# Layer 1 of an eight-part model: convolution and step sizes moved into the block of the input projection

## The edit

The normalisation n1 no longer transposes (want_T is false), and layer 1 writes its own transposed values into x_T instead of a tile of its own. The seven loads of layer 1's weights are issued by the sync engine inside the block of the RMS normalisation. The projection and the convolution become one block, unrolled: the ssm products come first in each group, ScalarE writes the first tap of a batch straight into hT after the batch's two groups and applies silu there in place to the batch before, and VectorE adds the taps in place, one half of the channels after each of its copies of small products. The copy of xn (staged) is gone. The step sizes are computed after the last group, with ScalarE's two Exp next to each other.

```diff
--- before.py
+++ after.py
@@ -83,7 +83,7 @@
                 pool.wait_ge(done, 5)
 
 
-def layernorm(nc, keep, tag, want_T=True, rms_T=None, scratch=None, arrived=None):
+def layernorm(nc, keep, tag, want_T=True, rms_T=None, scratch=None, arrived=None, loads=()):
 
 
 
@@ -105,6 +105,11 @@
         s3 = stats[:].rearrange("p (t k) -> p t k", k=6)
 
         with nc.Block() as block:
+
+            @block.sync
+            def _(sp):
+                for dst, src, sem in loads:
+                    sp.dma_start(dst, src).then_inc(sem, 16)
 
             @block.vector
             def _(dve):
@@ -1004,29 +1009,27 @@
             s_b = S + PAD
             with ExitStack() as st3:
                 c3 = Core(nc, st3, "l1q")
-                xn = c3.sb("xn", [P, N])
-                layernorm(nc, keep, "l1a", rms_T=xn, scratch=hT[:, 0])
-                staged = c3.sb("staged", [P, 2, GW])
+                xn = keep.x_T
+                loaded = c3.sem("loaded")
+                layernorm(nc, keep, "l1a", rms_T=xn, scratch=hT[:, 0], loads=[
+                    (w_in[:], a["L1_attn_w_in"], loaded), (scale[:], a["L1_attn_norm_scale_col"], loaded),
+                    (w_out[:], a["L1_attn_w_out"].rearrange("(k p) d -> p k d", p=P), loaded),
+                    (conv_w[:].rearrange("p f k -> p (f k)"), a["L1_attn_conv_w_cols"], loaded),
+                    (conv_b[:], a["L1_attn_conv_b_cols"], loaded),
+                    (a_log[:], a["L1_attn_A_log"].rearrange("(o h) -> o h", o=1).broadcast_to([P, H]), loaded),
+                    (dt_bias[:], a["L1_attn_dt_bias"].rearrange("(o h) -> o h", o=1).broadcast_to([P, H]), loaded)])
                 spare = c3.sb("spare", [1, 1])
+                low, soft = c3.sb("low", [P, NT, H]), c3.sb("soft", [P, NT, H])
                 acc = c3.ps("acc", [P, 5, GW])
                 acc_t = c3.ps("acc_t", [P, 2, GW])
-                loaded, scaled, staged_ready = c3.sem("loaded"), c3.sem("scaled"), c3.sem("staged_ready")
-                acc_ready, acc_done = c3.sem("acc_ready"), c3.sem("acc_done")
+                scaled, acc_ready, acc_done = c3.sem("scaled"), c3.sem("acc_ready"), c3.sem("acc_done")
                 tok_ready, tok_done, padded = c3.sem("tok_ready"), c3.sem("tok_done"), c3.sem("padded")
-                JOBS = [("gate", 0), ("gate", 1), ("ssm", 0), ("ssm", 1), ("bc", 0)]
+                begun, tapped, conv_ready, h_ready = c3.sem("begun"), c3.sem("tapped"), c3.sem("conv_ready"), c3.sem("h_ready")
+                chain_sem, low_ready, a_ready = c3.sem("chain"), c3.sem("low_ready"), c3.sem("a_ready")
+                soft_ready, act_chain = c3.sem("soft_ready"), c3.sem("act_chain")
+                JOBS = [("ssm", 0), ("ssm", 1), ("gate", 0), ("gate", 1), ("bc", 0)]
                 J = len(JOBS)
                 with nc.Block() as block:
-
-                    @block.sync
-                    def _(sp):
-                        for dst, src in [(w_in[:], a["L1_attn_w_in"]), (scale[:], a["L1_attn_norm_scale_col"]),
-                                         (w_out[:], a["L1_attn_w_out"].rearrange("(k p) d -> p k d", p=P)),
-                                         (conv_w[:].rearrange("p f k -> p (f k)"), a["L1_attn_conv_w_cols"]),
-                                         (conv_b[:], a["L1_attn_conv_b_cols"]),
-                                         (a_log[:], a["L1_attn_A_log"].rearrange("(o h) -> o h", o=1).broadcast_to([P, H])),
-                                         (dt_bias[:], a["L1_attn_dt_bias"].rearrange("(o h) -> o h", o=1).broadcast_to([P, H]))]:
-                            sp.dma_start(dst, src).then_inc(loaded, 16)
-                        sp.wait_ge(loaded, 16 * 7)
 
                     @block.gpsimd
                     def _(pool):
@@ -1035,74 +1038,109 @@
 
                     @block.tensor
                     def _(pe):
-                        pe.sem_inc(acc_done, 5)
-                        pe.sem_inc(tok_ready, 2)
-                        pe.sem_inc(tok_done, 2)
+                        cols = {"gate": 0, "ssm": O_SSM, "bc": O_B}
                         pe.wait_ge(scaled, 1)
-                        cols = {"gate": 0, "ssm": O_SSM, "bc": O_B}
-                        with pe.Fori(0, B) as b:
-                            for k in range(2):
-                                for i, (kind, f) in enumerate(JOBS):
-                                    n = k * J + i
-                                    pe.wait_ge(acc_done, b * (2 * J) + (n + 1))
-                                    o = cols[kind] + f * P
-                                    nc.tensor.matmul(acc[:, n % 5], w_in[:, o:o + P],
-                                                     xn[:, ds((b * 2 + k) * GW, GW)], start=True, stop=True).then_inc(acc_ready, 1)
-                                pe.wait_ge(staged_ready, b * 2 + (k + 1))
-                                pe.wait_ge(tok_done, b * 2 + (k + 1))
-                                for j in range(TG):
-                                    ins = nc.tensor.matmul(acc_t[:, k, j * TM:(j + 1) * TM], staged[:, k, j * P:(j + 1) * P],
-                                                           w_in[:, O_DT:O_DT + TM], start=True, stop=True)
-                                ins.then_inc(tok_ready, 1)
+                        for g in range(NG):
+                            x = xn[:, g * GW:(g + 1) * GW]
+                            for i, (kind, f) in enumerate(JOBS):
+                                n = g * J + i
+                                if n >= 5:
+                                    pe.wait_ge(acc_done, n - 4)
+                                o = cols[kind] + f * P
+                                nc.tensor.matmul(acc[:, n % 5], w_in[:, o:o + P], x, start=True, stop=True).then_inc(acc_ready, 1)
+                            if g >= 2:
+                                pe.wait_ge(tok_done, g - 1)
+                            for j in range(TG):
+                                ins = nc.tensor.matmul(acc_t[:, g % 2, j * TM:(j + 1) * TM], x[:, j * P:(j + 1) * P],
+                                                       w_in[:, O_DT:O_DT + TM], start=True, stop=True)
+                            ins.then_inc(tok_ready, 1)
 
                     @block.scalar
                     def _(act):
                         bring_table(nc, keep, spare, ACT.Silu)
-                        with act.Fori(0, B) as b:
+                        act.wait_ge(loaded, 16 * 7)
+                        act.wait_ge(padded, 1)
+
+                        def take(g):
+                            b, k = divmod(g, 2)
+                            here = slice(g * GW, (g + 1) * GW)
+                            for i, (kind, f) in enumerate(JOBS):
+                                n = g * J + i
+                                act.wait_ge(acc_ready, n + 1)
+                                src = acc[:, n % 5]
+                                if kind == "gate":
+                                    ins = nc.scalar.activation(gate[:, f, here], src, ACT.Silu)
+                                elif kind == "ssm":
+                                    at = b * s_b + PAD + k * GW
+                                    ins = nc.scalar.copy(ssm[:, f, at:at + GW], src)
+                                else:
+                                    nc.scalar.copy(bT[:, here], src[0:DS])
+                                    ins = nc.scalar.copy(cT[:, here], src[DS:2 * DS])
+                                ins.then_inc(acc_done, 1)
+
+                        def begin(b):
+
+                            act.wait_ge(acc_done, (b * 2 + 1) * J + 2)
+                            for f in range(F2):
+                                at = b * s_b + K - 1
+                                nc.scalar.activation(hT[:, f, b * S:(b + 1) * S], ssm[:, f, at:at + S], ACT.Copy,
+                                                     scale=conv_w[:, f, K - 1:K]).then_inc(begun, 1)
+
+                        def light(b):
+                            for f in range(F2):
+                                act.wait_ge(conv_ready, b * F2 + (f + 1))
+                                h = hT[:, f, b * S:(b + 1) * S]
+                                nc.scalar.activation(h, h, ACT.Silu, bias=conv_b[:, f:f + 1]).then_inc(h_ready, 1)
+
+                        for b in range(B):
                             for k in range(2):
-                                for i, (kind, f) in enumerate(JOBS):
-                                    n = k * J + i
-                                    act.wait_ge(acc_ready, b * (2 * J) + (n + 1))
-                                    here = ds((b * 2 + k) * GW, GW)
-                                    src = acc[:, n % 5]
-                                    if kind == "gate":
-                                        ins = nc.scalar.activation(gate[:, f, here], src, ACT.Silu)
-                                    elif kind == "ssm":
```

(110 more changed lines are left out.)

## What the kernel has to compute

```python
def _mamba_fwd(x, norm_scale, w_in, conv_weight, conv_bias, A_log, dt_bias, w_out):
    xn = x * rsqrt(mean(x * x, -1) + EPS) * norm_scale        # N_EMBD = 128
    proj = xn @ w_in                                          # 128 -> 644 columns
    gate, ssm_in = proj[..., :256], proj[..., 256:512]        # D_INNER = 256
    dt_raw = proj[..., 512:516]                               # 4 heads
    B, C = proj[..., 516:580], proj[..., 580:644]             # D_STATE = 64
    xp = pad(ssm_in, 3 steps ahead of each sequence)          # D_CONV = 4
    conv = conv_bias + sum(conv_weight[k] * xp[:, k:k + T, :] for k in range(4))
    h = silu(conv)
    dt = softplus(dt_raw + dt_bias)
    A_bar = exp(-exp(A_log) * dt)
    # states: s_t = A_bar_t * s_(t-1) + B_t * dt_t * h_t ; y_t = C_t . s_t  (per head)
    y = y * silu(gate)
    return x + y @ w_out

x = _layernorm(x + _L0_ffn_ref(x, ...))      # the normalisation ahead ("n1")
x = _layernorm(x + _L1_attn_ref(x, ...))     # the sublayer above
```

## Where the time went without the edit

| | us |
|---|---|
| time, median of 3 (lowest, highest) | 2835.16 (2834.97, 2835.88) |
| the profiled execution's own time, and its span | 2832.26, 2830.5 |
| normalisation n1: first instruction | 1130.75 |
| RMS normalisation of layer 1: first instruction | 1148.70 |
| block of the projection: first instruction | 1166.02 |
| first and last instruction of the projection proper | 1172.36, 1216.75 |
| first tap of the convolution, last silu | 1223.45, 1254.72 |
| first instruction of the scan | 1255.18 |
| ScalarE in one group of the projection: 2 silu of 597 ns, 4 copies of 578 to 586 ns | 3.5 |
| ScalarE in one batch of the convolution: 2 first taps of 1132 ns, 2 silu of 1148 ns | 2.3 + 2.3 |
| VectorE busy between 1190 and 1216 | 4.0 of 26 |

### One profiled run, no edit

How to read it: one execution, slowest core, us unless ns; L and a number is a source line. 1 busy time by engine, 2 the same in 40 slices (tenths; PEclk the granted TensorE clock), 3 DMA queues, 4 the chain that set the end, 5 groups by cost and what they waited for, 6 DMA issues and landing times. The chain is left out here.

```text
span 2830.5 us, 62516 instructions
## 1 busy us (share of the span) xinstructions
PE 2234.1 (79%) x20701; PEld 1268.2 (45%) x20702; DVE 1811.6 (64%) x3507; ACT 1344.3 (47%) x2474; POOL 560.5 (20%) x820
## 2 busy tenths in 40 slices
PE   3599999999985999649948769999994898543362
PEld 2133333333343777326635545555552465332242
DVE  4799999999975333458933767777776333584602
ACT  2388888888852333452224237777773132201021
POOL 2222222222210000015500002222221401230073
PEclk9699999999997999768969889999997999866576
DMA  2211111111111000000042000000004111003024
GB/s 65 87 34 34 32 34 33 33 34 34 32 59 30 0 0 0 7 0 1 0 148 71 0 17 20 19 19 19 19 19 128 37 37 37 26 1 90 3 43 78
DMA packets 98648, 97.61 MB, mean 34 GB/s; under 512 B 15520, under 2 KB 72332, under 8 KB 98316
## 3 DMA queue, kind: packets, MB, share of 16 engines
q1 hardware_dynamic: 90892, 88.13, 10.8%
q0 software_dynamic: 7680, 8.53, 1.7%
HBM read 63.71 MB, written 24.53 MB: 31 GB/s over the span
## 5 line engine op out<-in xcount | busy, mean ns | idle before, releaser
L873 DVE TENSOR_REDUCE l0h_negmax<-l0h_s 128x1 f32<-128x1024 f32 x528 | 633.4, 1221 | 53.3 <-PE l0h_s L790 26.3
L860 ACT ACTIVATE l0h_pT<-l0h_s 128x512 f32<-128x512 f32 x1024 | 555.7, 595 | 166.8 <-PE l0h_s L798 166.7
L2145 DVE TENSOR_REDUCE l2a_negmax<-l2a_sc 128x1 f32<-128x1024 f32 x256 | 309.9, 1215 | 136.5 <-PE l2a_sc L2047 136.5
L2125 ACT ACTIVATE l2a_pT<-l2a_sc,l2a_negmax 128x1024 f32<-128x1024 f32 x256 | 285.4, 1115 | 113.0 <-DVE l2a_negmax L2145 112.9
L798 PE MATMUL l0h_s<-l0h_qs,l0h_ks 112*32 112x512 bf16 x4096 | 336.5, 389 | 0.0
L809 PE MATMUL l0h_mix<-l0h_pT,l0h_vs 128*32 128x256 f32 x4096 | 311.8, 380 | 0.0
L2047 PE MATMUL l2a_sc<-l2a_qT,l2a_kT 64*128 64x512 f32 x512 | 256.2, 619 | 1.2 <-ACT l2a_qT L2111 1.2
L2047 PE MATMUL l2a_sc<-l2a_qT,l2a_kX 64*128 64x512 f32 x512 | 254.4, 619 | 0.0
L790 PE MATMUL l0h_s<-l0h_ks,l0h_qs 32*128 32x512 bf16 x1056 | 208.8, 393 | 25.8 <-DMA l0h_qs<-l_query_parts 18.6
L752 POOL TENSOR_TENSOR l0h_qs<-l0h_diag,l0h_mcut 16x1024 bf16<-16x1024 bf16 x65 | 138.3, 2128 | 293.7 <-DVE l0h_mcut L883 293.7
L798 PEld LDWEIGHTS l0h_s<-l0h_qs,l0h_ks 112*32 112x32 bf16 x4096 | 99.8, 93 | 180.4 <-ACT l0h_pT L860 105.9
(11 more groups left out here) (670 smaller groups left out, 3519.9 us busy)
## 6 DMA issues: line engine op xcount, KB each, us to landing
l0h_qs<-l_query_parts SPq DMA_DIRECT2D x402, 32.0 KB
l2a_kX<-l2a_kT SPq DMA_DIRECT2D x64, 128.0 KB, 2.3
l0h_ks<-l_key_parts SPq DMA_DIRECT2D x268, 16.0 KB
l0h_ks<-l_key_parts SPq DMA_DIRECT2D x134, 32.0 KB
l1f_w<-in_L_ffn_e_W SPq DMA_DIRECT2D x1, 4096.0 KB
l1f_wg<-in_L_ffn_e_Wg SPq DMA_DIRECT2D x1, 4096.0 KB
l_query_parts<-l0p_parts SPq DMA_DIRECT2D x8, 384.0 KB, 2.5
l_key_parts<-l0p_parts SPq DMA_DIRECT2D x8, 384.0 KB, 2.4
```

Source lines behind the costliest of these rows:

```text
L860: nc.scalar.activation(pT[:, t % TR, o * GW:(o + 1) * GW], s2[:, o], ACT.Exp, scale=INV).then_inc(exp_done, 1)
L873: nc.vector.tensor_reduce(negmax[:, q, 0, t:t + 1], s1[:, t % 2], AX.X, ALU.max, negate=True).then_inc(max_done, 1)
L2125: nc.scalar.activation(pT[:, kt % RING], sc[:, slot], ACT.Exp, bias=negmax[:, slot:slot + 1], accum_out=total[:, kt % RING:kt % RING + 1]) ...
L2145: nc.vector.tensor_reduce(negmax[:, slot:slot + 1], sc[:, slot], AX.X, ALU.max, negate=True).then_inc(max_done, 1)
```

## Expected

Only layer 1 up to the scan's start was to change, where one engine at a time sets the pace. Savings of 2.3 + 5.4 + 21.9 = 29.6 us, perhaps 2 more, gave 2805 us, range 2797 to 2812.

## Timing with the edit

New time over old: 0.9861, so faster.

| | before | changed |
|---|---|---|
| time, median (lowest, highest) | 2835.37 (2834.97, 2835.88) | 2797.32 (2786.67, 2803.19) |
| profiled execution, its span | 2832.26, 2830.5 | 2798.42, 2796.7 |
| n1, first instruction | 1130.75 | 1130.91 |
| RMS normalisation, first instruction | 1148.70 | 1146.57 |
| first projection matmul | 1172.36 | 1164.54 |

The changed kernel is faster: ratio 0.9861, 95% interval 0.9831 to 0.9892. A second comparison of the same two kernels gave 2797.66 us and 0.9884 (0.9866 to 0.9901). The forecast was 2805 with a range from 2797 to 2812.

The account below looks back on a forecast made before the run.

Parts of the forecast that it names:

- The stretch: Layer 1, first projection matmul to last silu: forecast to fall from 82.4 to 60.5 us, 21.9 less.
- The unused transposition: End of layer 1's normalisation: without it, VectorE's scaling ends the stage instead of ScalarE's last copy, 2.3 us sooner.
- The earlier loads: Ahead of the projection: weight loads issued 17 us earlier let the scaling of w_in run at once, 5.4 us sooner.
- The six taps of the last batch: End of the convolution: they remain after the projection, chained in place at 1.31 us each, 7.9 us, hiding table loads.
- the pacemaker: Projection with convolution: ScalarE sets the pace at 11.5 us a batch, against TensorE's 10.3.
- three quarters of the taps: Convolution: this share of VectorE's 24 taps, 28.8 us before, was to run beside the projection.
- the first group: Start of the projection: counted as slow; perhaps 2 us more gained if it meets a clock raised by the transpositions.
- the scan left out of the sum: Layer 1's scan: expected to start at the slow clock both ways, so no gain was counted for it.
- all later stages: Behind the scan: no change of time, since only layer 1 up to the scan's start was to change.
- The feared loss: Scan: kept at 1.2 GHz by TensorE's stalls and the new order, kernel about 2,900 us; slower given chance 0.02.

## Looking back

### Why the prediction named the right pieces and was too small in its sum

**The main cause.** The kernel is faster, 2797.3 against 2835.4 us, above all because the convolution's taps now run beside the projection and no longer all behind it. With the three later taps and the silu moved back behind the projection, all else changed, the kernel took 2813.3 us. The stretch from the first projection matmul to the last silu then took 74.7 us instead of 57.8. The overlap alone is 16.9 us, the largest single part of the gain. The other 7.7 us of that stretch (82.4 before) are 2.3 for a first group at the full clock and 5.4 for the rest of the new order. In that version the first of VectorE's 24 adds comes 7.4 us sooner behind TensorE's last product, now that no block boundary and no table loads of the step sizes stand between them; adding in place costs 2.0 us more.

**The terms that held.** The unused transposition was put at 2.3 us: the next stage begins 15.7 us after the first instruction of the normalisation instead of 18.0. The earlier loads were put at 5.4 us: from the start of the RMS normalisation to the first projection matmul it takes 18.0 instead of 23.7 us. The six taps of the last batch were put at 7.9 us, 1.31 each: 7.75 measured, 1.29 each.

**A term right in size and not in make-up.** The prediction made ScalarE the pacemaker, with 7.0 us of copies, 2.2 of first taps and 2.3 of silu, 11.5 us a batch. A batch took 11.56 us, but ScalarE was busy for only 10.59 of them. Its copies took 6.3 us, and in each of the last two batches it waited 0.85 us for VectorE's taps, a wait that the prediction counted once. The pace is that of a loop through three engines: ScalarE frees a bank, TensorE makes a group, VectorE copies its small products and adds three taps, ScalarE applies silu and only then frees the next bank. That the two errors nearly cancel is luck. Nor did three quarters of the taps run beside the projection, as the prediction counted: nine of 24 were left, as VectorE adds the third batch's last three only after the last group's small products.

**The first mis-sized term: the first group.** The sum kept the projection's first ten matmuls at the slow clock, 6.8 us, and named up to 2 us more as a mere possibility. They took 4.56 us, 2.3 less, with a granted clock of 1.00 instead of 0.65. Before, TensorE stood still for 7.6 us between the transpositions and the projection; changed, for 1.9 us. With the loads put back the pause was 7.25 us and the group took 6.41 us. So the early loads pay twice: the wait itself, and the clock that had fallen by its end. The stretch was forecast at 60.5 us and took 57.8; 2.3 of these 2.7 us are the group. (The three parts that the prediction names for the stretch, 52 us to the third batch's silu, 7.9 of taps and a last silu of 1.15, make 61.0 and not 60.5. Measured, that silu ended after 49.6 us.)

**The step that failed: the scan left out of the sum.** The prediction expected the scan to start at the slow clock both ways, which it does, and took from this that its time would not change. It fell from 168.8 us (167.8 in a second profile) to 164.0 us (164.0 again). The fast clock came back 29.5 us after the scan's start instead of 37.8. With the 2.7 us of the stretch these 4.8 us make 7.5, nearly all of the gap between 29.6 forecast and 37.2 measured at the end of the scan; the loads, 5.7 us instead of 5.4, are the rest. About 1.0 of the 4.8 us is a clock that fell again in the last 4.7 us of the old kernel's scan, in the first profile and not in the second. The cost of the slow start is real. With TensorE given matmuls that nobody reads until shortly before the scan, the scan took 155.5 us and the kernel 2788.7.

**Why the clock came back earlier is not settled.** The length of TensorE's pause is ruled out: with 35 us of pause instead of 15 the changed kernel's scan still took 164.0 us, and with 16 instead of 40 the old kernel's still took 168.8. Chance of a single profile is unlikely, since the moments of return, 29.5 and 37.8 us, came back in second profiles. A later start by itself is not it either: with the taps back behind the projection the scan began 16 us later and behaved the same. What is left is where the scan starts against the moments at which the clock can change. These lie on a regular beat in each trace. The old kernel's scans started 3.1 to 3.2 us behind a beat, the changed kernel's 1.2 to 1.3 with either pause, and that of the changed kernel with its weight loads put back into the projection's block, which took 158.4 us, 1.7. This was seen, not steered: three distances, none of them chosen, and no run shifted the scan alone. The Trainium skill, page "TensorE: Matmul & The Clock Gate", section "Part 1: The HAM clock gate (the "warmup" mystery)", says that the chip judges activity in windows that run on freely and do not start with the kernel, so that the moment of change depends on where in a window the first matmul lands. The three distances above fit that. The size does not: the section puts the variation at 0.5 us either way from run to run, and the same scan got the fast clock 15.4, 29.5 or 37.8 us after its start, the same to 0.1 us in second profiles.

**Behind the scan.** The forecast counted all later stages as unchanged. One later expert stage was 3.3 us longer in the changed kernel (215.1 us instead of 211.8, and 215.3 instead of 211.7 in second profiles): its clock fell for 7 us, with 7 matmuls in 6.8 us instead of 14 in 7. The old kernel with TensorE busier ahead of the scan, whose time did not change, took 214.5 there, so this follows no edit of that stage. A loss of the whole kernel is not shown: from the end of the scan on, the old kernel took 1406.5 and 1411.3 us in two profiles and the changed one 1409.9 and 1409.3.

**The feared loss** was a scan held at 1.2 GHz throughout, some 2,900 us. Nothing of it came. TensorE's waits behind ScalarE in the projection are 0.97 us long, and its clock between 1182 and 1209 us was 1.00.

### What to carry to other kernels

A stage in which one engine works alone is best folded into a neighbour in which it idles. To forecast the new pace, sum each engine's work per batch, and also follow the chain of waits round from one batch to the next: here a loop through ScalarE, TensorE and VectorE took 11.56 us, while the busiest engines worked for 10.59. A wait ahead of dense matmuls costs more than its length when the clock falls in it (5.3 us of wait and 1.9 us of slow matmuls here), yet taking it away can be cancelled further on: with the weight loads put back the kernel was not slower, 2796.9 us. Where a long stage starts at the slow clock, allow for several us either way in everything that moves its start. Compare the stages one by one and not only the totals, and repeat the profile of both kernels before a few us in an unedited stage are read as an effect. Matmuls that only hold the clock are a lever (8.6 us here).

### What the runs showed of the hardware

- The scan kept TensorE busy by the profile, 15.0 of 15.0 us, and still ran at 1.2 GHz, up to 37.8 us after its start; at 2.4 GHz the same code issued 119 matmuls in 15 us instead of 70. The busy share did not show the clock; the count of matmuls did.
- Vector adds chained in place, each waiting for the one before, cost 7.75 / 6 = 1.29 us each, against 28.79 / 24 = 1.20 for adds that alternate between the two halves of the channels, so that each waits for the last but one.
- The changed kernel's nine runs spread over 18.6 us (2786.67 to 2805.22), and the mean granted clock of a run goes with its time: 0.892 at 2803.19 us, 0.899 at 2786.67. The version with TensorE kept busy stayed within 1.2 us in four runs (2787.99 to 2789.20), and the one with the weight loads put back within 1.9 us, so four runs do not show that the busy TensorE made the times steadier.
- A table load of ScalarE took 1.28 us and the next instruction began at once. The Trainium skill, page "ScalarE: Activation LUTs", section "What ACT_TABLE_LOAD costs", adds about 1.38 us of drain to each switch; no such gap stands around the three loads of the step sizes here, which with their functions took 4.9 us from 1214.13 to 1219.06.
